# Attention 2 of a two-layer transformer: which engine copies the values' bank to SBUF once a stage

### What is the reference?

```python
Q = (query @ Wq.T).reshape(B, QL, HEADS, HEAD_DIM)
K = kv_k.reshape(KV, HEADS, HEAD_DIM)
V = kv_v.reshape(KV, HEADS, HEAD_DIM)
scores = jnp.einsum('bqhd,khd->bhqk', Q, K) * SCALE
attn = jax.nn.softmax(scores, axis=-1)
out = jnp.einsum('bhqk,khd->bqhd', attn, V).reshape(B, QL, HIDDEN)
return out @ Wo.T
```

### What was edited?

The copy of bank 7 at the second step of stages 1 to 31 moves from ScalarE's program to VectorE's, with its two waits and its signal. VectorE does it ahead of the units of that step. The last copy, behind the loop, stays on ScalarE.

```diff
                 def _(act):
                     for G in range(STAGES * NM):
                         H, m = divmod(G, NM)
-                        if H and m == 1:
-                            act.wait_ge(value_mm, NM * H)
-                            if H > 1:
-                                act.wait_ge(packed, 16 * 2 * (H - 1))
-                            nc.scalar.copy(osb[:], ps[:, 7, :]).then_inc(sums_taken, 1)
                         for j in range(HG):
                             n = G * HG + j
                             act.wait_ge(score_mm, n + 1)
...
+                    def take_values(H):
+
+                        dve.wait_ge(value_mm, NM * H)
+                        if H > 1:
+                            dve.wait_ge(packed, 16 * 2 * (H - 1))
+                        nc.vector.tensor_copy(osb[:], ps[:, 7, :]).then_inc(sums_taken, 1)
+
                     RECIPROCAL = 6

                     for e in first:
                         unit(*e)
                     for G in range(STAGES * NM):
                         H, m = divmod(G, NM)
+                        if H and m == 1:
+                            take_values(H)
                         if H and m == RECIPROCAL:
                             reciprocals(H - 1)
                             if H == STAGES - 1:
```

### What did one profiled run look like?

One profiled execution on the slowest core, in us unless ns is written; L12 is line 12 of the kernel. 1 busy time (PEld: TensorE's weight loads), 2 busy tenths in 40 slices (PEclk: granted clock), 3 DMA queues, 4 the chain that ended last, 5 costly groups with the idle time before them and its releaser, 6 DMA issues. The chain is left out here.

```text
span 2115.7 us, 40519 instructions
## 1 busy us (share of the span) xinstructions
PE 1963.6 (93%) x15964; PEld 995.9 (47%) x15964; DVE 1557.3 (74%) x2056; ACT 1346.4 (64%) x2652; POOL 334.2 (16%) x333
## 2 busy tenths in 40 slices
PE   6993999997669999999999999999999999998994
PEld 3653989996323333333333333333333333356773
DVE  3537112213789999999999999999999999823454
ACT  1220444441037878888888888888888888863321
POOL 0001334431310100000000000000000000002473
PEclk9995999997569999999999999999999999999997
DMA  4302778775820313103222103221102000011135
GB/s 148 94 11 72 233 219 256 255 218 162 116 22 17 58 47 42 20 13 38 30 37 25 20 17 34 30 39 22 20 21 81 8 10 10 8 36 38 46 102 167
DMA packets 168417, 150.45 MB, mean 71 GB/s; under 512 B 89594, under 2 KB 136678, under 8 KB 167462
## 3 DMA queue, kind: packets, MB, share of 16 engines
q1 hardware_dynamic: 158822, 122.16, 25.0%
q0 software_dynamic: 9408, 25.70, 3.8%
HBM read 108.30 MB, written 32.37 MB: 66 GB/s over the span
## 5 line engine op out<-in xcount | busy, mean ns | idle before, releaser
L1102 DVE TENSOR_REDUCE maxp<-banks 128x2 f32<-128x1024 f32 x1024 | 1237.0, 1222 | 28.6 <-PE banks L1096 28.2
L1813 ACT ACTIVATE pring<-banks 128x512 f32<-128x512 f32 x2048 | 1111.1, 596 | 200.6 <-PE banks L1678 80.1
L1693 PE MATMUL banks<-pring,vcur 128*17 128x256 f32 x8192 | 641.9, 387 | 9.0 <-ACT osb L1807 8.1
L1678 PE MATMUL banks<-qst,kst 50*128 50x512 f32 x2048 | 512.0, 497 | 0.3 <-DMA qst<-maxima 0.3
L1096 PE MATMUL banks<-kst,qst 50*128 50x512 f32 x2048 | 421.3, 409 | 32.9 <-DVE maxp L1102 19.0
L1678 PEld LDWEIGHTS banks<-qst,kst 50*128 50x128 f32 x2048 | 192.4, 184 | 430.5 <-ACT pring L1813 408.9
L1693 PEld LDWEIGHTS banks<-pring,vcur 128*17 128x17 f32 x8192 | 138.8, 95 | 380.4 <-issue 193.2
L822 ACT ACTIVATE hT<-banks,b 128x128 f32<-128x128 f32 x295 | 107.9, 368 | 189.0 <-PE banks L758 174.4
L1096 PEld LDWEIGHTS banks<-kst,qst 50*128 50x128 f32 x2048 | 197.9, 190 | 54.1 <-DVE maxp L1102 36.2
L960 DVE TENSOR_SCALAR yo<-banks,wblock 128x256 f32<-128x256 f32 x59 | 28.5, 484 | 225.1 <-PE banks L767 225.1
L1650 POOL TENSOR_TENSOR osb<-osb,pairs 64x512 f32<-64x512 f32 x31 | 39.4, 1271 | 718.2 <-DMA pairs<-osb 718.2
(11 more groups left out here) (330 smaller groups left out, 1269.2 us busy)
## 6 DMA issues: line engine op xcount, KB each, us to landing
w1r<-in_L_ffn_w SPq DMA_DIRECT2D x59, 640.0 KB, 4.4
kst<-key_parts SPq DMA_DIRECT2D x18, 512.0 KB
key_parts<-ksp SPq DMA_DIRECT2D x32, 256.0 KB, 3.1
w2all<-in_L_ffn_w SPq DMA_DIRECT2D x12, 640.0 KB, 8.2
qst<-query_parts SPq DMA_DIRECT2D x90, 64.0 KB
kf<-in_kT SPq DMA_DIRECT2D x16, 256.0 KB, 5.7
vcur<-in_v SPq DMA_DIRECT2D x16, 256.0 KB, 8.9
yb<-expert_rows SPq DMA_DIRECT2D x8, 512.0 KB, 5.8
```

The source lines that it names most:

```text
L1102: return nc.vector.tensor_reduce(maxp[:, :, hp, qt, kb], ps[:, base:base + 2, :], X, ALU.max)
L1678: nc.tensor.matmul(ps[:, score_bank(n), :], kst[g % 2][rows, h, kt * P:(kt + 1) * P], qst[i][rows, h, :], start=True, stop=True).then_inc( ...
L1693: mm = nc.tensor.matmul(ps[VR * j:VR * j + VC, 7, cols], vcur[g % 2][:, 2 * m + j // 2, 2 * h + j % 2, :], pring[:, (G % 2) * HG + j, cols ...
L1813: nc.scalar.activation(pring[:, n % (2 * HG), :], ps[:, score_bank(n), :], ACT.Exp, scale=float(DH) ** -0.5).then_inc(exp_done, 1)
```

### What were the times without the change?

| | |
|---|---|
| median of 3 runs | 2119.1 us (2116.89 to 2120.65) |
| profiled execution | 2117.39 us, span 2115.7 us, mean granted TensorE clock 0.948 |
| 738 to 1212 us (12 stages), 474.00 us | PE busy 470.42, DVE 466.40, ACT 417.36, POOL 30.57; granted clock 1.00 |
| L1813, exponentials, 2048 | 1111.1 us busy, 596 ns each |
| L1102, maxima, 1024 | 1237.0 us busy, 1222 ns each; 28.6 us idle before them |
| L1807, copy of bank 7, 31 | 587 to 593 ns, first at 654.9 us, last at 1856.3 us |

### Did it help?

The kernel now needs 0.67% more time.

The changed kernel takes 2132.6 us (median of 10 runs, 2125.47 to 2136.73) against 2118.6 us (10 runs, 2110.11 to 2121.63): 14.0 us more (0.7%), a ratio of 1.0067 with a 95% interval of 1.0049 to 1.0084. Its profiled execution took 2135.87 us, span 2134.1 us, at a mean granted TensorE clock of 0.948, as before.

The account below looks back on a forecast made before the run. It took TensorE to set the pace within a stage, stopping once a stage until the copy is out. 30 stages x 0.53 us = 16 us, 2119 + 16 = 2135; it predicted 2134 us, likely between 2127 and 2142.

Parts of the forecast that it names:

- TensorE as the pace, with a stop at each copy: Second attention, 32 stages: TensorE's values follow at 1.22 us; once a stage they wait until bank 7 is copied out.
- The place in the queue: VectorE's queue: the copy begins only behind the old stage's last maximum, some 0.4 to 0.5 us later than now.
- The length of the copy: Copy of 128x512 from a bank: 692 ns on VectorE against 592 on ScalarE.
- The sum: Whole kernel: 30 stages x 0.53 us = 16 us, so 2119 + 16 = 2135; predicted 2134 us.
- The term per stage: Values restarting bank 7: near 1259.45 instead of 1258.90, 0.5 to 0.55 us more a stage, multiplied as 0.53.
- the fifth maximum: Fifth of VectorE's six maxima from 1252.55, each about 1.22 us; ends near 1258.65, only then can the copy begin.
- the last stage: Last stage of the second attention: has no maxima and loses nothing.
- The rival, VectorE's throughput: VectorE at its limit: extra 0.69 us onto each of 30 stages, 21 us, 2140; no separate chance given.
- The way to the other side, ScalarE's pace: ScalarE's exponentials as pace: 0.47 us a stage comes back, 30 x 0.47 = 14 us, 2105; chance of faster 0.05.

### Why was the prediction right?

**The main cause.** The kernel became 14.0 us slower because TensorE stands 0.50 us longer, at 27 of 30 places and a little less or more at the other three, until bank 7 is copied out: 0.41 us because VectorE gets to the copy only behind a maximum that it is still working on, and 0.09 us because VectorE takes 0.68 us for the copy and ScalarE 0.59. TensorE sets the pace and never makes such a stop good. The profile books the wait of the values for the copy at 22.5 us instead of 8.1.

**TensorE as the pace, with a stop at each copy.** The prediction held that TensorE sets the pace of a stage and that each delay of the copy goes onto the time in full. Right. It took this from the values following at 1.22 us also right after a stop, when the other engines waited for TensorE, and the changed kernel shows the same step with ScalarE idle for 1.00 us. When ScalarE made the copy but was held back until the maximum was done, the copy came 0.61 us later behind the closing values, TensorE's values came 0.60 us later, and the kernel took 2136.6 us instead of 2118.9. A delay of the copy goes onto the time in full.

**The place in the queue.** The prediction let VectorE begin the copy only when the last maximum of the old stage is done. Right: forecast as 0.4 to 0.5 us later than ScalarE's copy, measured as 0.41. The start of the copy is set by the maximum ahead of it and not by the moment at which the values are in: behind the maximum the copy began 1.25 us after the start of the closing values, and placed ahead of the maximum it began at 0.70 us. The Trainium skill (PSUM — Partial Sum Buffer, Engine vs sequencer instructions) states that the queues of ScalarE, VectorE and GpSimd are strictly first in, first out. The trace agrees.

**The length of the copy.** Forecast as 0.10 us more (692 against 592 ns from rows), measured as 0.09 (0.68 against 0.59 us).

**The sum.** Forecast as 30 x 0.53 = 16 us, which makes 2135 (the last line says 2134); measured +14.0 us, 2132.6 us. From first to last copy the kernel grew by 14.5 us, which is 30 x 0.48. The term per stage was slightly large, and its own rows would have made it larger still: the fifth maximum ends at 1258.65, and 0.69 us for the copy and 0.15 us to the values make 1259.49, 0.59 us later than 1258.90, not 0.50 to 0.55. It counted the copy from the recorded end of the maximum, but the copy began 0.09 us ahead of it (the two maxima from 1266.19 end at 1268.64, the copy starts at 1268.55). So the nearness of 0.53 to the measured 0.50 is in part luck of rounding. That the last stage, which has no maxima, puts nothing ahead of the copy was right: there VectorE stood idle for 1.23 us for the values before it copied.

**The rival, VectorE's throughput.** Its maxima touch one another in the trace for whole stages, which looks like an engine at its limit; by that each stage would have grown by the added 0.69 us, to 2140 us. An operation of 0.68 us added to VectorE in 31 stages, with the copy left on ScalarE, changed nothing that the times show (2118.2 against 2118.9 us); the trace has 0.3 us of cost in each of two stages with other work. The maxima touch because TensorE feeds one every 1.22 us and each is recorded at 1.22 us; behind the added operation they started 1.13 and 1.15 us apart. With the 0.35 us that VectorE stands idle at TensorE's stop anyway, it had caught up by the third maximum.

**The way to the other side, ScalarE's pace.** The prediction's other rival was that ScalarE sets the pace and gains by losing the copy; that would have given 14 us back, to 2105. With ScalarE's work put back beside VectorE's copy the kernel took 2132.3 us, the same as without it. ScalarE has slack: the change only lengthened its idle time at the copy to 1.00 us. That the weight loads of the scores are booked as waiting for ScalarE (408.9 us before, 408.3 after) is no sign of a limit: right after the stop in the changed kernel such a load is booked with the usual 0.42 us, though ScalarE had then been idle for 0.47 us.

**What VectorE could have won.** With its copy placed ahead of the last maximum, the stop at the copy is as short as it was on ScalarE (values 1.54 us apart, 1.58 before), but the kernel took 2128.2 us. The delay went over to the maximum that was put off and to the bank that TensorE wanted back from it, 0.25 us in the next step, and 3.9 us in all in two stages with other work. So VectorE's spare time, enough for unawaited work, doesn't mean that it can do a piece at the moment it is wanted.

### What carries over to other kernels?

Where one engine's copy opens a bank for TensorE, cost it by when it can begin in its engine's queue, not by whether the engine has time: look for the operation ahead of it (here a maximum of 1.22 us, worth 0.41 us of delay), add the difference in length, and multiply by the number of such places. An engine whose records touch may still have room; see whether its starts are locked to the ends of the engine that feeds it, whether it goes faster once it is behind, and whether it has idle time at the place where the work is added. And judge a move by all waits: moving the copy forward shortened the values' wait to 6.8 us on the page, under the 8.1 us of the kernel before, yet the kernel stayed 9.3 us slower, as the delay was booked elsewhere.

### What did the runs show of the hardware?

Records of VectorE overlap a little: an operation behind a maximum starts up to 0.09 us before the recorded end of it. Maxima recorded at 1.22 us started 1.13 us apart when VectorE was behind, and a small operation of 0.16 us started 1.13 us behind the start of a maximum. The Trainium skill (Perfetto Trace Analysis, Optimizing Scalar/DVE Operations) says that "the write-acknowledgement half overlaps with the next instruction", a half of the profiled overhead of an operation. The trace agrees in kind: the overlap here was 0.09 us. Where an engine is behind its feeder, the distance from one start to the next is therefore a better measure of its limit than the length of its records; where it is fed at the length of its records, as here over most of a stage, that distance is the feeder's.
